# Two of three scan steps take their input out of x' instead of loading w_x

### What is the reference?

```python
def _block(x, ...):                       # x: (b, c, h, w)
    t = ln(tokens(x), ln0_g, ln0_b)
    y1 = ln(t, ln1_g, ln1_b)
    t = t + (sigmoid(y1) * y1) @ W_out.T
    wht = ln(t, ln2_g, ln2_b) @ W_whiten.T
    kv = square(relu(wht @ W_key.T)) @ W_value.T
    return untokens(t + sigmoid(wht @ W_recep.T) * kv)

z = ln_c(x)                               # over the channels, no gains
x = x + _block(z) + _block(z.transposed_hw()).transposed_hw()
t = tokens(x)                             # (B, 16384, 128): this is x'
Wx = ln_t(t) @ W.T
Wx = batchnorm(Wx, gamma, beta)           # statistics over all B * 16384 tokens
yt = 0
for each token in order:                  # lax.scan
    yt = sigmoid(Wx[token] + yt @ V.T);  ys[token] = yt
x = untokens(t + ys)
```

### What does the change do?

REDO holds 22 of the steps 19 to 51 (19, 20, 22, 23, ..., 50): for them w_x isn't loaded. DVE multiplies x' by the row rs two steps ahead and writes the product into the slot's w_x half; PE then sums two products in one bank, wfs_T' (x' rs) with wfs = wf * bn_scale, and V_T' y, and ACT takes the sigmoid straight from the bank. The row rs of a step comes on all partitions by two products of 512 columns, in two banks: row_pick (54 partitions, one column of it broadcast to 128) picks the row's two fp32r parts out of y2_hi and y2_lo. The 22 rows are read from rs_rows while the pipeline drains, in eight transfers, and are split into the two parts by DVE after steps 1 and 2. The w_x of other steps is loaded as before; the tail is counted on other semaphores.

```diff
@@ -27,6 +27,7 @@
     SLOTS = 18
+    REDO = [s for s in range(SLOTS + 1, L - WARM) if (s - SLOTS) % 3]
     LN_EPS = 1e-5
@@ -52,6 +53,7 @@
         ones = sb("ones", C)
+        row_pick = sb("row_pick", len(REDO), f32r, rows=SQ + len(REDO))
         center = sb("center", C)
...
@@ -238,6 +241,24 @@
             return slot(s)[:, NC:2 * NC]
+        RP = SQ + len(REDO)
+        wf, diag, wfs_T = (value_T[:, k * C:(k + 1) * C] for k in range(3))
+        rse_rows = [ln0_rows[0:RP, t * N:(t + 1) * N] for t in range(TPS)]
+        rse_parts = [y2_hi[0:RP, :], y2_lo[0:RP, :]]
+        def rse_place(i):
+            return len(REDO) // 2 * (i % 2) + i // 2
+        def rse_spread(i, g):
+            bank = banks[4 + 2 * (i % 2) + g * CH // N]
+            return bank[:, g * CH % N:g * CH % N + CH]
+        def tail_due(s):
+            return 32 if s % SLOTS < AHEAD else 16
@@ -297,11 +318,23 @@
+            def load_rows():
+                sp.wait_ge(rse_split, 1)
+                raw = rs_rows.rearrange("(n k c) -> n k c", k=2, c=N)
+                half = len(REDO) // 2
+                for r in range(2):
+                    for t in range(TPS):
+                        first = TPS * REDO[r] + t + PAIR_B
+                        rows = raw[first:first + 3 * TPS * (half - 1) + 1:3 * TPS, 1, :]
+                        for at in (0, SQ):
+                            sp.dma_start(rse_rows[t][at + r * half:at + (r + 1) * half, :], rows).then_inc(rse_raw, 16)
             def load_tail(s):
                 for k in range(TPS):
                     sp.wait_ge(wx_stored[k], 16 * (s + 1))
-                sp.dma_start(wx_step(s), columns(wx_d, s)).then_inc(tail_in[s - L + WARM], 16)
+                sp.dma_start(wx_step(s), columns(wx_d, s)).then_inc(wx_in[s % SLOTS], 16)
@@ -319,6 +352,8 @@
                     load_xp(s) if m % 2 else load_wx(s)
+                if m == NT + 4:
+                    load_rows()
                 n = m - 10 - 3
@@ -334,7 +369,7 @@
                 sp.dma_start(columns(out, s), xp_step(s)).then_inc(out_done[s % 4], 16)
-                if s + SLOTS < L - WARM:
+                if s + SLOTS < L - WARM and s + SLOTS not in REDO:
                     for g in range(G):
@@ -477,10 +512,37 @@
                     v_y(g, warm_y[g])
+            def spread(i):
+                if i > 1:
+                    pe.wait_ge(redo_ok, G * (i - 1))
+                for t in range(TPS):
+                    mm = pe.matmul(banks[4 + 2 * (i % 2) + t][:, :], row_pick[:, rse_place(i):rse_place(i) + 1].to_broadcast([RP, C]),
+                                   rse_parts[t], start=True, stop=True)
+                mm.then_inc(redo_mm, 1)
             for s in range(L):
+                if s == 2:
+                    pe.transpose(banks[6][:, 0:C], wf_T[:, :], ident[:, :]).then_inc(wf_turned, 1)
+                if s == 6:
+                    pe.wait_ge(diag_ok, 2)
+                    pe.matmul(banks[7][:, 0:C], wf[:, :], diag[:, :], start=True, stop=True).then_inc(wfs_mm, 1)
+                if s == REDO[0]:
+                    pe.wait_ge(wfs_ok, 1)
                 for g in range(G):
                     pe.wait_ge(y_ok[g], WARM + s)
-                    v_y(g, group(wx_step(s - 1), g) if s else first_y[g])
+                    y = group(wx_step(s - 1), g) if s else first_y[g]
+                    if s in REDO:
+                        pe.wait_ge(redo_ok, G * REDO.index(s) + g + 1)
+                        pe.matmul(banks[g][:, 0:CH], wfs_T[:, :], group(wx_step(s), g), start=True, stop=False)
+                        pe.matmul(banks[g][:, 0:CH], V_T, y, start=False, stop=True).then_inc(z_mm[g], 1)
+                    else:
+                        v_y(g, y)
+                if s + 4 in REDO:
+                    if s + 4 == REDO[0]:
+                        pe.wait_ge(rse_split, 2)
+                        pe.wait_ge(rse_cut, 2 * TPS)
+                    spread(REDO.index(s + 4))
@@ -677,14 +739,46 @@
             for w in range(1, WARM):
-                dve.wait_ge(tail_in[w], 16)
+                dve.wait_ge(wx_in[(L - WARM + w) % SLOTS], tail_due(L - WARM + w))
                 for g in range(G):
                     argument(g, wx_step(L - WARM + w), w)
+            def scaled(i):
+                s = REDO[i]
+                dve.wait_ge(xp_in[s % SLOTS], 16 * (s // SLOTS + 1))
+                dve.wait_ge(added, TPS * (s - SLOTS + 1))
+                dve.wait_ge(redo_mm, i + 1)
+                for g in range(G):
+                    dve.tensor_tensor(group(wx_step(s), g), group(xp_step(s), g), rse_spread(i, g), ALU.mult).then_inc(redo_ok, 1)
+            loads = [0] * SLOTS
+            for s in range(L - WARM, L):
+                loads[s % SLOTS] += 16
             for s in range(L):
-                if s < L - WARM:
-                    dve.wait_ge(wx_in[s % SLOTS], 16 * (s // SLOTS + 1))
-                for g in range(G):
-                    argument(g, wx_step(s), WARM + s)
+                if s not in REDO:
+                    if s < L - WARM:
+                        loads[s % SLOTS] += 16
+                        dve.wait_ge(wx_in[s % SLOTS], loads[s % SLOTS])
+                    for g in range(G):
+                        argument(g, wx_step(s), WARM + s)
+                if s == 1:
+                    dve.wait_ge(rse_raw, 16 * 4 * TPS)
+                    for t in range(TPS):
+                        dve.tensor_copy(rse_parts[t], rse_rows[t]).then_inc(rse_cut, 1)
+                if s == 2:
+                    for t in range(TPS):
+                        dve.wait_ge(rse_cut, t + 1)
+                        dve.tensor_tensor(rse_parts[t][SQ:RP, :], rse_rows[t][SQ:RP, :], rse_parts[t][SQ:RP, :].bitcast(f32),
+                                          ALU.subtract).then_inc(rse_cut, 1)
+                if s == 3:
+                    dve.wait_ge(wf_turned, 1)
+                    dve.tensor_copy(wf[:, :], banks[6][:, 0:C]).then_inc(diag_ok, 1)
+                    dve.tensor_scalar(diag[:, :], ident[:, :], bn_scale[:, 0:1], None, ALU.mult).then_inc(diag_ok, 1)
+                if s == 8:
+                    dve.wait_ge(wfs_mm, 1)
+                    dve.tensor_copy(wfs_T[:, :], banks[7][:, 0:C]).then_inc(wfs_ok, 1)
+                if s + 2 in REDO:
+                    scaled(REDO.index(s + 2))
...
@@ -804,9 +898,15 @@
                     state(g, warm_y[g], w)
+            kept = 0
             for s in range(L):
+                kept += s not in REDO
                 for g in range(G):
-                    state(g, group(wx_step(s), g), WARM + s)
+                    if s in REDO:
+                        act.wait_ge(z_mm[g], WARM + s)
+                        act.activation(group(wx_step(s), g), banks[g][:, 0:CH], ACT.Sigmoid, bias=bn_bias[:, 0:1]).then_inc(y_ok[g], 1)
+                    else:
+                        state(g, group(wx_step(s), g), WARM - 1 + kept)
@@ -874,6 +974,8 @@
                         pool.tensor_tensor(rs_b[:, 0:2 * BLK], veps_b[:, :], neg_half[:, :], ALU.pow).then_inc(rs_b_ok, 1)
+                if is_tile(base, n0, NT):
+                    pool.memset(ln0_rows[:, :], 0.0).then_inc(rse_split, 1)
@@ -881,6 +983,8 @@
             pool.tensor_tensor(bn_small[:, 1:2], bn_small[:, 0:1], neg_half[:, 0:1], ALU.pow).then_inc(bn_pool, 1)
+            pool.tensor_tensor(row_pick[:, :], ident[0:RP, 0:len(REDO)], ident[0:RP, SQ:RP], ALU.add).then_inc(rse_split, 1)
```

More of the change, by code:

```diff
@@ L155, in metaformer_kernel @@
         late_diag_ok, late_row_mm, late_wx_ok = (sem(n) for n in ("late_diag_ok", "late_row_mm", "late_wx_ok"))
-        tail_in = sems("tail_in", WARM)
         wx_in, xp_in, out_done = sems("wx_in", SLOTS), sems("xp_in", SLOTS), sems("out_done", 4)
         z_mm, pre_ok, y_ok = sems("z_mm", G), sems("pre_ok", G), sems("y_ok", G)
+        rse_raw, rse_split, rse_cut, redo_mm, redo_ok = (sem(n) for n in ("rse_raw", "rse_split", "rse_cut", "redo_mm", "redo_ok"))
+        wf_turned, diag_ok, wfs_mm, wfs_ok = (sem(n) for n in ("wf_turned", "diag_ok", "wfs_mm", "wfs_ok"))
         added, compared, agreed, flag_mm, flag_part, flag_ok = (
@@ L794, in _ @@
             act.wait_ge(bn_ready, 1)
-            act.wait_ge(tail_in[0], 16)
+            act.wait_ge(wx_in[(L - WARM) % SLOTS], tail_due(L - WARM))
             for g in range(G):
```

### What does the profiler show before the change?

One profiled execution on the slowest core, in us unless ns is written; L12 is line 12 of the kernel. 1 busy time (PEld: TensorE's weight loads), 2 busy tenths in 40 slices (PEclk: granted clock), 3 DMA queues, 4 the chain that ended last, 5 costly groups with the idle time before them and its releaser, 6 DMA issues.

```text
span 1549.2 us, 32885 instructions
## 1 busy us (share of the span) xinstructions
PE 1439.3 (93%) x6385; PEld 985.4 (64%) x6385; DVE 1354.0 (87%) x5717; ACT 1334.8 (86%) x2742; POOL 1131.6 (73%) x1053
## 2 busy tenths in 40 slices
PE   3999999999999999999999999999999999897570
PEld 2666666666666666666666666666666666575350
DVE  4899999999999999999999999999999987796473
ACT  3899999999999999999999999999999987596471
POOL 5777777777777777777777777777777773199875
PEclk9999999999999999999999999999999999999996
DMA  2354545555554455555545455666655544899999
GB/s 93 128 155 156 157 155 157 160 163 163 162 151 158 157 155 156 161 163 163 162 156 152 158 156 187 210 217 217 212 195 177 186 154 151 303 360 417 418 413 375
DMA packets 129324, 305.48 MB, mean 197 GB/s; under 512 B 21888, under 2 KB 22016, under 8 KB 129280
## 3 DMA queue, kind: packets, MB, share of 16 engines
q1 hardware_dynamic: 128560, 304.17, 59.2%
q10 hardware_dynamic: 720, 0.86, 0.2%
HBM read 203.75 MB, written 101.20 MB: 197 GB/s over the span
## 4 chain that ended last, share of the span: by engine, by line
PE 86%; DMA 5%; POOL 2%; issue 2%; ACT 1%; DVE 1%; SPq 0%; POOLq 0%; DVEq 0%; ACTq 0%
PE bank L392 28%; PE bank L371 11%; PE bank L376 10%; PE bank L378 10%; PE bank L377 9%; PE bank L383 7%; PE bank L442 7%; PE bank L473 4%; DMA out<-ahead 2%; DMA arena<-w_x 2%; DMA out<-arena 1%; POOL ahead L891 1%; ACT tail L802 1%; POOL rs_a L849 0%; DMA arena<-rs_rows 0%
## 5 line engine op out<-in xcount | busy, mean ns | idle before, releaser
L392 PE MATMUL bank<-arena,value_T 128*128 128x512 f32 x1024 | 481.4, 592 | 0.4 <-DVE arena L636 0.4
L860 POOL TENSOR_TENSOR arena<-arena,ln_rows 128x512 f32<-128x512 f32 x128 | 164.7, 1287 | 240.2 <-ACT arena L755 240.2
L505 DVE BATCH_NORM_STATS2 st<-arena 128x6 f32<-128x128 f32 x1536 | 317.2, 273 | 8.3 <-POOL arena L863 8.3
L376 PE MATMUL bank<-y_hi,key_lo 128*128 128x512 f32 x512 | 323.5, 632 | 0.0
L392 PEld LDWEIGHTS bank<-arena,value_T 128*128 128x128 f32 x1024 | 183.9, 190 | 134.2 <-issue 122.6
L371 PE MATMUL bank<-ident,arena 128*128 128x128 f32 x1536 | 232.8, 274 | 13.6 <-ACT arena L762 12.0
L755 ACT ACTIVATE arena<-arena,shift,rs_a 128x128 f32<-128x128 f32 x512 | 209.8, 482 | 21.2 <-DVE shift L567 19.1
L849 POOL TENSOR_TENSOR rs_a<-veps_a,neg_half 128x8 f32<-128x8 f32 x129 | 211.4, 1639 | 14.5 <-POOL veps_a L845 6.6
L876 POOL TENSOR_TENSOR rs_b<-veps_b,neg_half 128x8 f32<-128x8 f32 x130 | 214.2, 1648 | 10.3 <-POOL veps_b L868 0.2
L371 PEld LDWEIGHTS bank<-ident,arena 128*128 128x128 f32 x1536 | 187.8, 142 | 51.4 <-ACT arena L762 15.5
L762 ACT ACTIVATE arena<-arena,shift,rs_a 128x128 f32<-128x128 f32 x512 | 210.1, 483 | 4.4 <-DVE shift L581 4.4
(11 more groups left out here) (126 smaller groups left out, 2940.6 us busy)
## 6 DMA issues: line engine op xcount, KB each, us to landing
arena<-rs_rows SPq DMA_DIRECT2D x130, 512.0 KB, 4.9
arena<-in_x_t SPq DMA_DIRECT2D x128, 256.0 KB, 4.8
arena<-in_x_c SPq DMA_DIRECT2D x128, 256.0 KB, 5.2
x_prime<-arena SPq DMA_DIRECT2D x128, 256.0 KB, 2.1
w_x<-arena SPq DMA_DIRECT2D x128, 256.0 KB, 5.0
ahead<-x_prime SPq DMA_DIRECT2D x40, 512.0 KB, 7.0
out<-ahead SPq DMA_DIRECT2D x40, 512.0 KB, 7.3
ahead<-w_x SPq DMA_DIRECT2D x30, 512.0 KB, 10.0
```

The costliest lines, as they stand in the source:

```text
L376: pe.matmul(bank, lo, m_hi, start=True, stop=False)
L392: return pe.matmul(p_kv[:, :], value_T[:, j * C:(j + 1) * C], hid[j], start=(j == 0), stop=(j == HB - 1))
L505: s_ = dve.bn_stats(st[k][:, 6 * j:6 * j + 6], tile[:, j * C:(j + 1) * C])
```

### What were the times without the change?

| | |
|---|---|
| time, median of 3 | 1552.2 us (1551.92 to 1553.7) |
| the profiled execution's own time | 1550.98 us |
| its span | 1549.2 us |
| mean granted TensorE clock | 0.988 |
| PE busy | 1439.3 us (93%) |
| DVE busy | 1354.0 us (87%) |
| ACT busy | 1334.8 us (86%) |
| POOL busy | 1131.6 us (73%) |
| DMA | 305.48 MB, mean 197 GB/s |
| HBM read, written | 203.75 MB, 101.20 MB |
| first and last scan product (L473) | 1333.5 and 1513.0 us |

### Faster or slower?

Change in run time: +0.24%.

| | before | after |
|---|---|---|
| time, median | 1551.03 us (13 runs) | 1554.78 us (13 runs) |
| lowest to highest | 1548.92 to 1555.28 us | 1552.67 to 1558.16 us |
| the profiled execution's own time | 1550.98 us | 1552.91 us |
| its span | 1549.2 us | 1551.1 us |
| DMA moved by the main queue | 304.17 MB | 292.81 MB |

The ratio is 1.0024, with a 95% interval of 1.0015 to 1.0033: the change makes the kernel slower by 0.24%, 3.8 us. The forecast was 1538 us, 13 us faster, with a range of 1527 to 1549.

The account below looks back on a forecast made before the run. Transfers bound the scan, then narrowly PE. From 1333.5 us, steps reach 1388, 1494 and 1516; POOL ends about 1527, the span 1532, plus 3 us allowance 1535, about 1538 us measured, range 1527 to 1549.

Parts of the forecast that it names:

- The forecast's sum: Whole scan, from its start at 1333.5 us: stretches of steps, POOL's last additions, last store and 3 us allowance, span 1535 us.
- That transfers limit the scan, and that 22 loads are worth 27.6 us: Scan before the change: queues move 419 GB/s; without 22 loads of 1.25 us they would finish about 1518 instead of 1545 us.
- That PE takes over as the limit in the recomputed steps: Recomputed stretch: three steps want 8.8 us of transfers and 9.6 us of PE, so PE limits narrowly.
- That the first recomputed product comes 54.6 us after the first product, plus an allowance of 3 us: Scan start: 11 warm and 19 plain steps at 1.82 us end at 1388 us; the 3 us were added separately.
- an allowance of 3 us: Added to the span for x' rows late to the first recomputed steps and for extra row transfers in the drain.
- That a recomputed step takes 3.9 us: PE in each recomputed step: 1.7 us present products, 1.7 us added fp32 products, 0.5 us for two single-pass products.
- the term for the spread: PE in each recomputed step: two single-pass products of 512 columns, 0.23 us each by the product on L376.
- The strongest way to slower: Recomputed steps take 4.8 us, products with alternating weights waiting for DVE, ACT or loads: 20 us more, 1558 us; slower 0.12.
- That POOL's last 12 steps and a store end the kernel: Kernel's end: POOL needs 12 x 2.44 us after 1495, so about 1527; after the last store the span ends 1532.

### Why was the prediction wrong?

The main cause: the recomputation put more time on PE and DVE than its 27.6 us of saved transfers gave back. Leaving out the 22 loads with nothing in their place brought the kernel before from 1551.2 to 1523.2 us; the recomputation then added 31.6 us, to 1554.8. About 15 of those 31.6 us are two costs that the forecast lacked: the preparation of the rows and weights, and half the price of spreading a row over the partitions. With both removed (which also makes the values of the recomputed steps wrong), the kernel took 1540.15 us, 0.9931 of the one before (0.9914 to 0.9947). The other 17 us, from 1523.2 to 1540.15, remain with both removed; they are mostly the time of the added products on PE, which is full in the recomputed steps, and the forecast had nearly all of them in its sum.

The forecast's sum, counted from the first product of the scan, was 201.5 us; it was 218.9. By steps:

- **That transfers limit the scan, and that 22 loads are worth 27.6 us**: right. Without them alone the gain was 28.0 us.
- **That PE takes over as the limit in the recomputed steps**: right. PE is full from 1400 to 1520 us and nothing in those steps waits for a transfer.
- **That the first recomputed product comes 54.6 us after the first product, plus an allowance of 3 us**: this step failed first. It took 67.6 us. The forecast gave the preparation (two casts, two subtractions, two copies and a scaling of the weights on DVE, two small products on PE) no time at all. A plain step of 1.82 us already had four DVE operations of 0.45 us spacing, so DVE had no room for more. With the preparation left out the stretch was 60.4 us: the preparation costs 7.2 us. Its casts of 54 x 512 took 0.85 and 1.48 us and its subtractions of 22 x 512 took 1.68 and 1.74, while POOL was adding with hardly a pause. PE stood idle for 1.8 and 3.1 us behind them. Its granted clock was then 0.62 and 0.53 in the windows from 1368 to 1372 us, so mostly at 1.2 GHz: 16 records took 5.48 us where 16 others took 3.78. How the 7.2 us divide between these, and whether POOL made DVE's operations longer, was not tried. Of the 5.8 us that the stretch of 60.4 is still over 54.6, about half lies in the first 22 steps: 43.0 us, and 42.3 in the kernel before, where the forecast's 1.82 us a step gives 40.0. The granted clock there was 0.77 and 0.80 from 1332 to 1340 us in the kernel before. The rest, 2.8 us, lies in the last eight steps, which hold spreads of rows on PE and the first multiplications on DVE, forecast to be off the chain. The x' rows, which the allowance was for, were not late.
- **That a recomputed step takes 3.9 us**: the mechanism was right, and the term for the spread was too small. It was put at two products of 0.23 us, after the fp32r products of the main loop; it cost 0.86 us in a step of 4.31 us. The main loop's products cover 128 partitions, these cover 54. Spread over 128 partitions, the two took 0.45 us, and the 34 steps from the first recomputed product to the first product of step 53 took 105.8 instead of 113.3 us; with ordinary instead of repeated columns as weights on 54 partitions nothing changed. The forecast for this stretch was 107.4 us (22 x 3.9 and 12 x 1.8). It was missed by 5.9 us only, although 19 spreads of it were 0.4 us dearer each, because the three others come before it. The strongest way to slower that was named, a recomputed step of 4.8 us because products with alternating weights wait, was half true: the loads of the spread were not hidden, while the products that alternate between the two sets of 128 x 128 weights took 0.43 us each, as forecast.
- **That POOL's last 12 steps and a store end the kernel**: right about POOL, wrong about the store. POOL needed 29.4 us from 1514.2 to 1543.6 (12 x 2.44 = 29.3), and DVE's comparison of the last state, which began at 1534.1, waited until POOL was through and then took the chain to the end. The end came 38.0 us after the first product of step 53 against about 36.5. With those additions cut to one column the time fell by 10.1 us. The forecast's own sum slips here: 12 x 2.44 after 1495 is 1524.3 and not 1527, and without these 2.7 us it would have been further off. As POOL now ends the work, the end is a fixed distance from the moment at which step 52 is reached: it was 38.0 us in the changed kernel, without the preparation, with the spread on 128 partitions and with both, so what was lost before it was lost whole.

So 10.0 us were missed ahead of the recomputed steps, 5.9 in them and 1.5 behind them, 17.4 in all. That the kernel with both costs removed comes near the 1538 forecast (202.7 us from its first product against 201.5) is in part luck: it is 1.3 us over in the first stretch, where the allowance for late x' rows covered something else, 1.6 under in the second and 1.5 over in the third.

The Trainium skill bears on two of these. Its page "TensorE: Matmul & The Clock Gate", section "LDWEIGHTS (loading the stationary operand)", says that loading weights of fewer rows takes the same time as loading 128, as only the columns count. The records agree (182 to 186 ns for 54 rows, 190 for 128), and yet the spread on 54 rows was slower, as its loads were not hidden; for the step's time the measurement decides. Its page "SBUF — State Buffer", section "Who interferes with whom", says that a DVE instruction with two SBUF inputs contends with a GpSimd (POOL) instruction that reads SBUF, and that the hold on the shared ports is "an exclusive lock". The trace agrees that the comparison's subtractions wait for POOL's additions: one of the four took 9.8 us, over eight full additions behind the scan, and all four took 1.43 us with additions of one column.

### What carries over to other kernels?

Before trading transfers for arithmetic, price everything that the new arithmetic needs once, and look for an engine with room at that moment; here the preparation fell into a stage in which DVE had four operations of 0.45 us in a step of 1.8, and it stopped the whole chain for 7.2 us. Take the price of a product only from rows with the same partitions, columns and neighbours; here the same type and width on 54 partitions instead of 128 cost 0.86 us for two instead of 0.45. And where a slow helper engine ends the work, find the moment from which it runs at its own pace; here that was the tail, 38.0 us from the end in each variant that kept POOL's additions, and all that delayed it was paid in full.

### What did the runs show of the hardware?

- Two fp32r products of 512 columns over 54 partitions, between fp32 products over 128, cost 0.86 us in the cycle (0.66 from the first to the next product's start, and 0.2 more in the first two records after them); over 128 partitions they cost 0.45. The repeated column as weights costs nothing: the cycle was 10.34 us with it and without. Why the loads of 54 partitions are not hidden was not tried.
- A subtraction of DVE with both inputs in SBUF could wait through many additions of POOL: 9.8 us in the kernel after, through eight of them, and 27.3 us with the loads left out alone, where POOL was furthest behind. But additions that follow one another are not enough for that. In the kernel before POOL also recorded no idle time beside the same subtractions, with eight additions in 10.65 us (1.33 us apart, against 1.22 in the kernel after), and none of the four took more than 1.5 us. What decides between the two is open. The three views, of the subtractions in the kernel before, of POOL beside them, and of the subtractions with the loads left out alone:

```profile
L693 DVE TENSOR_TENSOR ln_rows<-tail,zero_warm x4: 680/1480/1481, 1514.6 to 1518.0; 128x256 f32<-128x256 f32 x4
```
```profile
1509.93 10.65 POOL L891 TENSOR_TENSOR ahead<-ahead,tail 128x512 f32<-128x512 f32 x8
```
```profile
L698 DVE TENSOR_TENSOR ln_rows<-tail,zero_warm x4: 411/414/27322, 1487.3 to 1515.2; 128x256 f32<-128x256 f32 x4
```
